# Expert down matrices in one 128-partition transfer of 6144 B rows instead of a 128- and a 96-partition transfer

## The chip, the core and the metric

The kernel runs on one core of a Trainium2 chip. The metric is the device time of one execution in microseconds, taken as the median of the runs. Beside it there is one execution taken by the hardware profiler, from which all rows below are read.

## What is computed

The input x has 8 sequences of 512 tokens with 512 features. Four sublayers follow one another, each on a layer norm of x and added to x: a selective scan, a mixture of experts, an attention, and the same mixture of experts again with the same weights. The mixture of experts is what the change touches:

```python
E, K, H, I = (64, 6, 512, 352); CAP = 64
...
g = jnp.einsum('ech,ehi->eci', buf, w_gate)      # buf: up to CAP tokens of each expert
u = jnp.einsum('ech,ehi->eci', buf, w_up)
y = jnp.einsum('eci,eih->ech', jax.nn.silu(g) * u, w_down)
out_slots = y[flat_i, slot] * (flat_w * valid)[:, None]
...
x = x + _L0_attn_a_ref(_layernorm(x), ...)       # selective scan
x = x + _L0_ffn_ref(_layernorm(x), ...)          # experts, m = 0
x = x + _L0_attn_b_ref(_layernorm(x), ...)       # attention
x = x + _L0_ffn_ref(_layernorm(x), ...)          # experts, m = 1
```

Each token is sent to 6 of 64 experts; beside them a shared expert (704 hidden features) works on all tokens. All numbers are 32-bit floats.

## The kernel before

One plan, a long list of steps written by planning functions, is walked by all five engines; each engine does the steps of the list that are its own, and semaphores hold them in step. The list has the stages scan (with the front of the first mixture beside it), expert loop m = 0, attention, and the front and the expert loop of m = 1.

An expert loop goes over 32 pairs of experts. For pair p TensorE does: `expert_up` (L1119; first the wait for the gate and up matrices of both experts, then a small transpose at L1127, then 32 matmuls at L1133), four transposes of the next pair's tokens (L1116), `expert_down` of pair p - 1 (L1148; 12 matmuls at L1159), the combining of its rows (L1172), and three transposes of the hidden features (L1145). After some pairs a piece of the shared expert follows, either a gate and up block (L1036 and L1057, eight matmuls each, or L1043 and L1045 for the last, narrower one) or a down tile (L1071 and L1077). In the first loop about every third pair has such a piece; in the second the pieces are more.

The weights of an expert are 352 x 512 numbers in each of gate, up and down, 704 KB each. They lie in a ring of 6 experts (m = 0) or 5 (m = 1). SyncE issues all their transfers, in the order of the list: the `w_up` step (L2077) loads gate and up, each with one transfer to 128 partitions of 5632 B, after TensorE is done with the up matmuls of the expert that held the ring place; the `w_down` step (L2088) loads the down matrix after the expert's down matmuls. The ring place for a down matrix is a tile of 128 partitions x 3 x 512. Rows 0 to 255 of the matrix fill blocks 0 and 1 in a first transfer (L2094, two rows of 2048 B for a partition), rows 256 to 351 fill 96 partitions of block 2 in a second (L2096). The matmuls read 128, 128 and `LAST_I` = 96 partitions of the three blocks. Each of the two transfers adds 16 to the semaphore `down_in` of the ring place, and `expert_down` waits for the later value (L1151 and L1152).

GpSimd gathers the tokens of a pair with an indirect transfer (L1908, three pairs ahead) and adds the pair's results to the output rows with another (L1918). Such adds are done strictly one behind the other: `wait_order` (L1871) holds each until the one before has landed. These transfers go through a queue of their own (q0); those of SyncE go through q1.

In `lay_out` (L2184) the host gives the expert matrices to the kernel as they are.

Of the kernel before, what the change touches and what calls it, by code (L numbers as in the profile page):

```python
# [15 lines left out]
P = 128  # L16
BATCH, SEQ, H = 8, 512, 512
# [7 lines left out]
E, TOPK, INTER, CAP = 64, 6, 352, 64  # L25
# [45 lines left out]
IC = 3  # L71
LAST_I = INTER - 2 * P
# [21 lines left out]
RING_W, RING_X, RING_Y = (6, 5), (3, 3), (4, 5)  # L94
# [492 lines left out]
class Program:  # L587
# [177 lines left out]
    def semaphores(self, stages):  # L765
        sig = self.counter
# [12 lines left out]
        for i, stage in enumerate(stages):  # L779
            products, takes = [], []  # L780
            for kind, *key in stage:
# [4 lines left out]
                elif kind == "pcopy":  # L786
# [38 lines left out]
                          where=lambda m, q, t, s=s: q < DIRECT[m] and (q * QT + t) % OUT[m] == s)  # L825
                      for s in range(max(OUT))]
        self.so_stored = [sig(f"so_out{s}", "so", by=16,
                              where=lambda m, q, t, s=s: q < DIRECT[m] and (q * QT + t) % OUT[m] == s)
# [3 lines left out]
                if i[0] == "give" or i[0] == "so" and i[2] >= DIRECT[i[1]] and i[3] == last_abreast(i[1], i[3])]  # L832
# [10 lines left out]
                              where=lambda m, q, s=s: q % 2 == s and (m, q) != LAST_BESIDE) for s in range(2)]  # L843
# [6 lines left out]
        self.xe_in = [sig(f"xe_in{s}", "gather", by=16, where=lambda m, p, s=s: p % RING_X[m] == s) for s in range(3)]  # L850
        self.up_in = [sig(f"up_in{r}", "w_up", parts=range(2), by=16,
                          where=lambda m, e, i, r=r: e % RING_W[m] == r) for r in range(max(RING_W))]
        self.down_in = [sig(f"down_in{r}", "w_down", parts=range(2), by=16,
                            where=lambda m, e, i, r=r: e % RING_W[m] == r) for r in range(max(RING_W))]
        self.gate_made, self.up_made = sig("gate_made", "up"), sig("up_made", "up")
        self.gated, self.hidden = sig("gated", "up"), sig("hidden", "up")
        self.flipped, self.hid_turned = sig("flipped", "flip"), sig("hid_turned", "flip")
# [69 lines left out]
def tensor_engine(p, eng):  # L927
    nc, bank, PE = p.nc, p.bank, Queue(eng)
# [219 lines left out]
    def expert_down(m, k):  # L1148
        ring, f, nw = p.rings[1 + 2 * m], p.ff[m], RING_W[m]
        out = bank[ring.bank("down", m, k)]  # L1150
        for e in (2 * k, 2 * k + 1):  # L1151
            PE.wait_ge(p.down_in[e % nw], m, e, 1)  # L1152
        PE.wait_ge(p.hid_turned, m, k)
        PE.wait_bank(ring, "down", m, k)
        for j in range(IC):
            n = P if j < IC - 1 else LAST_I
            for half in range(2):
                mine = slice(half * CAP, (half + 1) * CAP)
                i = nc.tensor.matmul(out[mine, :], f["hT"][k % 2][0:n, j, mine],  # L1159
                                     f["ring"][(2 * k + half) % nw][2][0:n, j, :], start=j == 0, stop=j == IC - 1)  # L1160
        i.then_inc(*ring.made.up("down", m, k))
# [73 lines left out]
    def attn_out(b, t):  # L1235
# [4 lines left out]
        for r in range(REP):  # L1240
# [4 lines left out]
    work = {"constants": constants, "barrier": barrier, "turn": turn, "bc": bc, "dtr": dtr, "dt": dt, "sum": y_sum,  # L1245
            "gate": gate, "gate_wide": gate_wide, "sg": shared_gate, "su": shared_up, "sd": shared_down, "fold": fold, "merge": merge,
            "lists": lists, "xturn": x_turn, "up": expert_up, "flip": flip, "down": expert_down,
            "give": combine, "proj": attn_project,
            "values": attn_values, "score": score, "pflip": probs_flip, "weigh": weigh, "wo": attn_out}
# [701 lines left out]
def sync_engine(p, eng):  # L1951
    nc, d, SP = p.nc, p.d, Queue(eng)
# [135 lines left out]
    def w_down(m, e):  # L2088
        f, nw = p.ff[m], RING_W[m]
        r = e % nw  # L2090
        dn = f["ring"][r][2]
        if e >= nw:
            SP.wait_ge(p.rings[1 + 2 * m].made, "down", m, (e - nw) // 2)
        nc.sync.dma_start(dn[:, 0:2, :], d["w_down"][e, 0:2 * P, :].rearrange("(j p) h -> p j h", p=P)).then_inc(  # L2094
            *p.down_in[r].up(m, e, 0))
        nc.sync.dma_start(dn[0:LAST_I, 2, :], d["w_down"][e, 2 * P:, :]).then_inc(*p.down_in[r].up(m, e, 1))  # L2096

    def route1(m, q):
        if (m, q) == LAST_BESIDE:
# [33 lines left out]
    def x3(b, t):  # L2133
        if t == QT - 1:
# [3 lines left out]
    work = {"constants": constants, "barrier": barrier, "sums": sums, "x_in": x_in, "scan_w": scan_w, "ff_w": ff_w,  # L2138
            "bc_out": bc_out, "bc_in": bc_in, "x1": x1, "xn_out": xn_out, "fetch": fetch, "so": so, "xt_in": xt_in,
            "pads": pads, "w_up": w_up, "w_down": w_down, "route1": route1, "turnover": turnover, "xa_in": xa_in,  # L2140
            "attn_w": attn_w, "x3": x3}
    for kind, *key in p.plan:
# [33 lines left out]
def rope_factor():  # L2176
    f = np.float32
    inv = f(10000.0) ** (f(-2.0) * np.arange(HEAD // 2, dtype=f) / f(HEAD))
    theta = np.arange(SEQ, dtype=f)[:, None] * inv[None, :]
    both = (np.cos(theta) + np.sin(theta)).astype(f)  # L2180
    return np.ascontiguousarray(np.tile(np.concatenate([both, both], axis=1).T, (P // HEAD, 1)))


def lay_out(inputs):  # L2184
    g = {k: np.asarray(v) for k, v in inputs.items()}
    heads = np.arange(HEADS * HEAD).reshape(4, 4, HEAD).transpose(1, 0, 2).ravel()
    c = np.ascontiguousarray
    return {
        "x": c(g["L0_attn_a_x"].reshape(T, H)),
        "wxT": c(g["L0_attn_a_W_x"].T), "wdtT": c(g["L0_attn_a_W_dt"].T),  # L2190
        "par": c(np.stack([g["L0_attn_a_b_dt"], g["L0_attn_a_D_param"]], 1).reshape(HC, P, 2).transpose(1, 0, 2)),
        "A_log": c(g["L0_attn_a_A_log"]),
        "wqT": c(g["L0_attn_b_Wq"][heads].T), "bq": c(g["L0_attn_b_bq"][heads].reshape(HC, P).T),
        "wkT": c(g["L0_attn_b_Wk"].T), "bk": c(g["L0_attn_b_bk"].reshape(P, 1)),
        "wvT": c(g["L0_attn_b_Wv"].T), "bv": c(g["L0_attn_b_bv"]),
        "woT": c(g["L0_attn_b_Wo"].T[heads]), "bo": c(g["L0_attn_b_bo"]),
        "gate_wT": c(g["L0_ffn_gate_w"].T),
        "w_gate": c(g["L0_ffn_w_gate"]), "w_up": c(g["L0_ffn_w_up"]), "w_down": c(g["L0_ffn_w_down"]),
        "sw_gate": c(g["L0_ffn_sw_gate"]), "sw_up": c(g["L0_ffn_sw_up"]), "sw_down": c(g["L0_ffn_sw_down"]),
        "rope": rope_factor(),  # L2200
    }
# [24 lines left out]
```

## Time and profile before

| | us |
|---|---|
| Median of 3 runs | 3056.68 |
| Lowest and highest run | 3055.64, 3058.74 |
| The profiled execution, its span | 3057.4 |
| TensorE matmuls busy | 2742.0 (90%) |
| VectorE, ScalarE, GpSimd busy | 1789.4, 1298.1, 1529.0 |
| DMA packets, bytes | 198955, 557.76 MB |
| w_down transfers | 128 of 512 KB and 128 of 192 KB |

The profiled execution's own time is its span; the median of the runs lies 0.7 us below it. The busy share of TensorE is high over the whole span, but it is an average over four stages with different limits, so the views below are read by stage. The share of the DMA engines is the mean of the core's 16 engines; where transfers of two queues overlap it can exceed 1. In the waits, "issue" stands for time in which an engine waited for nothing that the profile shows.

### The profile page before, as it was taken

How to read it: one execution, taken by the hardware profiler on the slowest of the kernel's cores; microseconds unless marked ns; L12 is line 12 of the kernel's file. 1: busy time of each engine (PE TensorE's matmuls, PEld its weight loads, DVE VectorE, ACT ScalarE, POOL GpSimd, SP SyncE). 2: the span in 40 equal slices, each digit the busy share in tenths (PEclk: the TensorE clock that was granted, in tenths of full speed). 3: DMA queues.
4: the chain of work that ended last, by engine and by line, in shares of the span. 5: the costliest groups of instructions: out<-in, count | busy, mean ns of one | idle time of the engine just before them, and what ended most of it. 6: DMA issues, size and time to landing. Idle time of an engine off the chain costs nothing.

```text
span 3057.4 us, 37567 instructions
## 1 busy us (share of the span) xinstructions
PE 2742.0 (90%) x13484; PEld 1445.2 (47%) x13484; DVE 1789.4 (59%) x3787; ACT 1298.1 (42%) x2689; POOL 1529.0 (50%) x944
## 2 busy tenths in 40 slices
PE   4668889898998879988868999999899999999998
PEld 2455555555555534333325555555544444444443
DVE  5899999999999742222236666665624444222222
ACT  4557576675866411110107666766722220111111
POOL 6999999999999702212125555555500001121211
PEclk7769999998998989989979999999999999999999
DMA  5344544545545479999960000000225323999997
GB/s 194 141 167 153 195 172 161 192 155 182 180 167 174 141 273 352 340 336 341 336 201 1 29 29 29 29 29 15 89 87 181 121 86 130 312 334 336 342 348 219
DMA packets 198955, 557.76 MB, mean 182 GB/s; under 512 B 24880, under 2 KB 26800, under 8 KB 198256
## 3 DMA queue, kind: packets, MB, share of 16 engines
q1 hardware_dynamic: 180624, 513.27, 48.7%
q0 software_dynamic: 17088, 40.90, 5.8%
q8 instruction: 106, 1.74, 0.2%
q10 hardware_dynamic: 1056, 1.18, 0.1%
q14 instruction: 81, 0.66, 0.1%
HBM read 479.50 MB, written 75.79 MB: 182 GB/s over the span
## 4 chain that ended last, share of the span: by engine, by line
PE 54%; DVE 3%; ACT 2%; POOL 2%; issue 2%; DMA 1%; POOLq 0%; SPq 0%; DVEq 0%; ACTq 0%
PE bank L1133 11%; PE bank L1159 5%; PE bank L1036 5%; PE bank L1057 5%; PE bank L1071 5%; PE bank L1184 5%; PE bank L1241 4%; PE bank L1218 3%; PE bank L1206 2%; PE bank L1230 2%; POOL arena L1940 2%; PE bank L1116 1%; PE bank L1172 1%; ACT arena L1763 1%; PE bank L1043 1%
## 5 line engine op out<-in xcount | busy, mean ns | idle before, releaser
L1844 POOL TENSOR_TENSOR arena<-arena 128x1024 f32<-128x1024 f32 x256 | 607.5, 2373 | 7.9 <-PE bank L986 5.0
L1692 ACT ACTIVATE bank<-arena 128x512 f32<-128x512 f32 x512 | 346.6, 689 | 317.6 <-DVE arena L1330 198.5
L986 PE MATMUL bank<-arena 128*128 128x128 f32 x2048 | 306.3, 303 | 146.1 <-POOL arena L1850 145.8
L1940 POOL TENSOR_TENSOR arena<-arena 128x2048 f32<-128x2048 f32 (+3 forms) x128 | 296.9, 2323 | 276.4 <-DVE arena L1560 276.3
L986 PEld LDWEIGHTS bank<-arena 128*128 128x128 f32 x2048 | 260.4, 156 | 231.7 <-POOL arena L1850 186.2
L1763 ACT ACTIVATE arena<-arena 128x256 f32<-128x256 f32 (+3 forms) x512 | 287.3, 566 | 148.8 <-DVE arena L1551 125.2
L1133 PE MATMUL bank<-arena 128*64 128x352 f32 x2048 | 343.1, 491 | 0.0
L1850 POOL TENSOR_TENSOR arena<-arena 128x512 f32<-128x512 f32 x256 | 333.8, 1304 | 17.5 <-DVE arena L1330 17.5
L1330 DVE TENSOR_TENSOR_SCAN arena<-bank,arena 128x512 f32<-128x512 f32 x256 | 310.7, 1214 | 26.5 <-POOL arena L1844 19.4
L1330 DVE TENSOR_TENSOR_SCAN bank<-bank,arena 128x512 f32<-128x512 f32 x256 | 308.4, 1205 | 0.0
L1057 PE MATMUL bank<-arena 128*128 128x512 f32 x640 | 288.3, 593 | 7.6 <-ACT arena L1719 7.6
L1908 POOL DMA_INDIRECT arena<-scratch_xn,arena x64 | 68.6, 1072 | 449.1 <-DVE arena L1519 215.4
L1036 PE MATMUL bank<-arena 128*128 128x512 f32 x640 | 290.6, 597 | 1.7 <-ACT arena L1664 1.7
L1071 PE MATMUL bank<-arena 128*128 128x512 f32 x640 | 286.3, 598 | 0.0
L1492 DVE TENSOR_TENSOR arena<-arena,bank 128x352 f32<-128x352 f32 x64 | 33.3, 521 | 354.8 <-issue 226.4
L1551 DVE CUSTOM_DVE_ANT_0 arena<-bank,arena 128x256 f32<-128x256 f32 (+3 forms) x512 | 220.9, 487 | 24.1 <-PE bank L1206 15.8
L1133 PEld LDWEIGHTS bank<-arena 128*64 128x64 f32 x2048 | 149.9, 146 | 160.8 <-issue 155.8
L1737 ACT ACTIVATE arena<-bank 128x352 f32<-128x352 f32 x64 | 29.7, 464 | 419.8 <-PE bank L1133 410.6
L1353 DVE TENSOR_TENSOR arena<-arena,bank 128x512 f32<-128x512 f32 x80 | 54.7, 683 | 246.1 <-PE bank L1057 245.3
L1057 PEld LDWEIGHTS bank<-arena 128*128 128x128 f32 x640 | 120.5, 190 | 160.1 <-issue 145.9
L1752 ACT ACTIVATE arena<-bank,arena 128x512 f32<-128x512 f32 x64 | 44.0, 687 | 349.1 <-PE bank L1159 326.9
L1334 DVE TENSOR_TENSOR arena<-bank,arena 128x512 f32<-128x512 f32 x256 | 177.0, 691 | 18.1 <-DVE bank L1330 0.5
(145 smaller groups left out, 4159.0 us busy)
## 6 DMA issues: line engine op xcount, KB each, us to landing
arena<-scratch_bc SPq DMA_DIRECT2D x128, 1024.0 KB, 5.4
arena<-in_w_gate SPq DMA_DIRECT2D x128, 704.0 KB
arena<-in_w_up SPq DMA_DIRECT2D x128, 704.0 KB
arena<-in_w_down SPq DMA_DIRECT2D x128, 512.0 KB
arena<-in_w_down SPq DMA_DIRECT2D x128, 192.0 KB
scratch_x<-arena SPq DMA_DIRECT2D x16, 1024.0 KB, 4.5
scratch_xn<-arena SPq DMA_DIRECT2D x15, 1024.0 KB, 4.1
arena<-scratch_x SPq DMA_DIRECT2D x44, 256.0 KB, 6.0
```

The lines of the kernel that those rows point to most:

```text
L986: i = nc.tensor.matmul(y[:, t * P:(t + 1) * P], w[:, n, t * P:(t + 1) * P], p.ident, is_transpose=True, start=False, stop=g == GROUPS - 1 ...
L1036: i = nc.tensor.matmul(out[:, :], f["swg"][:, c, j * P:(j + 1) * P], xnT[:, c, :], start=c == 0, stop=c == HC - 1)
L1057: i = nc.tensor.matmul(out[:, :], f["swu"][:, c, j * P:(j + 1) * P], xnT[:, c, :], start=c == 0, stop=c == HC - 1)
L1071: nc.tensor.matmul(out[:, :], f["shT"][:, j, t * P:(t + 1) * P], f["swd"][:, j, :], start=j == 0, stop=False)
L1133: i = nc.tensor.matmul(bank[1 + w][mine, 0:INTER], f["xeT"][k % 2][:, c, mine], f["ring"][(2 * k + half) % nw][w][:, c, :], start=c == 0, ...
L1330: nc.vector.tensor_tensor_scan(out=banks[n][:, :] if n else h[:, n, :], data0=banks[n][:, :], data1=h[:, n, :], initial=0.0, op0=ALU.mult, ...
L1551: nc.vector.tensor_tensor_reduce(out=p.sc[i % NSC][:, 0:width], in0=bank[c][:, 0:width], in1=p.amask[:, SEQ - width:], scale=-SCALE, scala ...
L1692: nc.scalar.activation(bank[p.da_bank(k, n)][:, :], block_of(p.dt, b, c), ACT.Exp, scale=p.alog[:, c, state:state + 1]).then_inc(*p.decaye ...
L1763: nc.scalar.activation(p.pr[n % 2][:, c, OFFSET[t]:OFFSET[t] + width], p.sc[i % NSC][:, 0:width], ACT.Exp, scale=-1.0, bias=p.nb[:, k % 2, ...
L1844: nc.gpsimd.tensor_tensor(out=p.hb[k % HB], in0=over(block_of(p.dtx, b, c), 1, NG), in1=p.bc[k // 2 % NBC][:, 0], op=ALU.mult).then_inc(*p ...
L1850: nc.gpsimd.tensor_tensor(out=h, in0=h, in1=p.bc[k // 2 % NBC][:, 1, 0, :], op=ALU.mult).then_inc(*p.weighted["pool"].up(k))
L1940: nc.gpsimd.tensor_tensor(out=own, in0=own, in1=over(p.rden[:, k % 2, :], 2, width), op=ALU.mult).then_inc(*p.divided.up(k))
```

## The change

The host pads each down matrix with 32 zero rows to 384 rows and lays it out by partition: for partition p the rows p, 128 + p and 256 + p stand behind one another, 6144 B. One transfer to 128 partitions then fills all three blocks of the ring place; partitions 96 to 127 of block 2 receive zeros, which no matmul reads. The matrix has 768 KB instead of 704. `down_in` gets one addition of 16 for an expert instead of two, and `expert_down` waits for it. Nothing moves in the list of steps.

```diff
-        self.down_in = [sig(f"down_in{r}", "w_down", parts=range(2), by=16,
-                            where=lambda m, e, i, r=r: e % RING_W[m] == r) for r in range(max(RING_W))]
+        self.down_in = [sig(f"down_in{r}", "w_down", by=16, where=lambda m, e, r=r: e % RING_W[m] == r)
+                        for r in range(max(RING_W))]
...
-            PE.wait_ge(p.down_in[e % nw], m, e, 1)
+            PE.wait_ge(p.down_in[e % nw], m, e)
...
-        nc.sync.dma_start(dn[:, 0:2, :], d["w_down"][e, 0:2 * P, :].rearrange("(j p) h -> p j h", p=P)).then_inc(
-            *p.down_in[r].up(m, e, 0))
-        nc.sync.dma_start(dn[0:LAST_I, 2, :], d["w_down"][e, 2 * P:, :]).then_inc(*p.down_in[r].up(m, e, 1))
+        nc.sync.dma_start(dn.rearrange("p j h -> p (j h)"), d["w_out"][e]).then_inc(*p.down_in[r].up(m, e))
...
+    down = np.pad(g["L0_ffn_w_down"], ((0, 0), (0, IC * P - INTER), (0, 0)))
+    full = down.reshape(E, IC, P, H).transpose(0, 2, 1, 3)
...
-        "w_gate": c(g["L0_ffn_w_gate"]), "w_up": c(g["L0_ffn_w_up"]), "w_down": c(g["L0_ffn_w_down"]),
+        "w_gate": c(g["L0_ffn_w_gate"]), "w_up": c(g["L0_ffn_w_up"]), "w_out": c(full.reshape(E, P, IC * H)),
```

## Rows read from the trace of the kernel before

**Rows 1.** The page, 40 equal slices of the span (76.4 us each): GB/s.

```profile
GB/s 194 141 167 153 195 172 161 192 155 182 180 167 174 141 273 352 340 336 341 336 201 1 29 29 29 29 29 15 89 87 181 121 86 130 312 334 336 342 348 219
```

**Rows 2.** Stretches: length; PE, PEld, DVE, ACT, POOL busy; PEclk, DMA share, GB/s.

```profile
1120.00:1146.00 26.00, 25.58 (x120) 11.29 (x118) 5.99 (x17) 3.06 (x6) 2.95 (x3) 0.92 0.55 204
1127.00:1546.00 419.00, 371.54 (x1831) 157.71 (x1830) 100.43 (x287) 49.70 (x97) 79.80 (x61) 0.93 1.03 337
1146.00:1266.00 120.00, 115.65 (x606) 49.96 (x602) 32.50 (x93) 17.01 (x33) 27.19 (x21) 1.00 1.04 350
1270.00:1550.00 280.00, 237.17 (x1138) 99.20 (x1136) 62.05 (x177) 29.63 (x58) 50.82 (x39) 0.90 1.04 335
2594.00:3032.00 438.00, 438.00 (x2074) 192.55 (x2071) 108.07 (x300) 54.23 (x105) 81.85 (x62) 1.00 1.00 327
```

**Rows 3.** Waits of TensorE, 1270 to 1550: total us, times, longest us.

```profile
PE bank L1127 <- issue: 38.2, 14, 4.6
```

**Rows 4.** The chain in order of time, parts of loop 1: start us, us, what.

```profile
1145.07 4.88 PE bank L1133 x32
...
1154.99 4.88 PE bank L1133 x32
...
1263.63 2.17 issue
...
1275.32 3.44 PE bank L1036 x8
1278.76 3.43 PE bank L1057 x8
...
1513.75 4.29 PE bank L1071 x10
...
1543.99 2.14 issue
1546.13 0.24 PE bank L1127
```

**Rows 5.** SyncE's DMA issues in order of time: start us, us, what.

```profile
1126.86 0.33 SPq L2085 DMA_DIRECT2D arena<-in_w_gate  x1
...
1339.29 4.56 SPq L2096 DMA_DIRECT2D arena<-in_w_down  x1
...
2146.51 1.64 SPq L2006 DMA_DIRECT2D arena<-in_sw_down  x2
...
2812.70 0.46 SPq L2096 DMA_DIRECT2D arena<-in_w_down  x1
```

**Rows 6.** Packets from 1083 and from 1085 us; then four stretches as in rows 2.

```profile
DMA packets 259, 0.72 MB, mean 414 GB/s; under 512 B 135, under 2 KB 135, under 8 KB 259
DMA packets 235, 0.48 MB, mean 381 GB/s; under 512 B 11, under 2 KB 11, under 8 KB 235
...
1083.00:1084.75 1.75, 1.75 (x5) 0.73 (x5) 1.66 (x4) 0.00 (x0) 0.00 (x0) 1.00 1.03 414
1085.00:1086.25 1.25, 1.25 (x5) 0.53 (x3) 1.21 (x2) 0.00 (x0) 0.00 (x0) 1.00 1.00 381
1086.50:1088.50 2.00, 2.00 (x6) 0.58 (x4) 1.97 (x5) 0.00 (x0) 0.00 (x0) 1.00 1.07 329
1471.00:1475.00 4.00, 4.00 (x12) 1.94 (x12) 0.00 (x0) 1.02 (x2) 0.13 (x1) 1.00 1.05 285
```

**Rows 7.** Stretches as in rows 2, while the shared down matrix is loaded.

```profile
2155.00:2157.00 2.00, 1.71 (x20) 1.34 (x18) 1.95 (x11) 1.79 (x7) 1.82 (x2) 1.00 1.03 386
2157.25:2158.50 1.25, 0.74 (x5) 0.51 (x6) 1.25 (x9) 1.25 (x5) 1.25 (x1) 1.00 0.90 172
```

**Rows 8.** DMA queues, 1127 to 1546 us: packets, MB, share of 16 engines.

```profile
q1 hardware_dynamic: 38168, 123.96, 86.1%
q0 software_dynamic: 6906, 16.77, 16.4%
```

**Rows 9.** Waits of SyncE, 2594 to 3032: total us, times, longest us.

```profile
SPq L2085 <- PE bank L1133: 228.1, 29, 13.2
```

## The prediction

> **What bounds the kernel now.** I read the page's slices first. The bytes moved per second stand at 336 to 352 GB/s in two stretches, about 1146 to 1530 us and 2600 to 3010 us, and lower nearly everywhere else [rows 1]. These are the two expert loops (m = 0 and m = 1), the only places where the changed matrices are loaded. The table by stage separates them [rows 2]. In the second loop TensorE is busy for 438.00 of 438 us at a granted clock of 1.00: whatever happens to the transfers there, the loop can't end earlier. In the first loop the DMA engines are as full (share 1.03 to 1.04), but TensorE is busy for only 237.17 of 280 us between 1270 and 1550, and its mean granted clock there is 0.90, a mix of its two levels (1.2 and 2.4 GHz), against 1.00 between 1146 and 1266. So loop 1 changes its limit at about 1266 us. The waits name it: L1127, the first TensorE instruction of an expert pair, which stands behind the waits for the gate and up matrices, lost 38.2 us in 14 waits put down to "issue" [rows 3]. A wait of that kind has no engine to blame; it is the weights that are late. The chain shows it pair by pair: an undisturbed light pair takes 1154.99 - 1145.07 = 9.92 us, and from 1263.63 us on most pairs have an "issue" of some 2 to 4 us ahead of L1127, the last one at 1543.99 [rows 4]. SyncE shows the other side of the full queue: the second w_down transfer of one expert took 4.56 us to issue at 1339.29, and 0.46 us in the second loop at 2812.70 [rows 5].
>
> So the price of the change is read from one place: the pace at which loop 1 gets its weights. The first loads that wait for a pair to be done (pair 3) are issued at 1126.86 [rows 5]; pair 31, the last, starts at 1546.13 [rows 4]. That is 419.3 us for 29 pairs, 14.46 us a pair.
>
> **Why a transfer's shape can matter there.** I cut the full stretches finely; the packet sizes tell which matrix was moving [rows 6]. From 1083 us 124 packets over 512 B carry nearly all of 0.72 MB, some 5.6 KB each: gate and up rows, at 414 GB/s with the engines full (share 1.03). From 1085 us 224 such packets carry 0.48 MB, some 2.1 KB each: w_down rows, at 381 GB/s (share 1.00). Then, as the end of w_down, its 96-partition part, meets the next gate matrix, the engines are still full (1.07) and carry only 329. In the saturated part of loop 1 such a stretch is wider: 1471 to 1475 carries 285 GB/s at share 1.05. Full engines with a third fewer bytes mean that packets take longer, and it is the neighbourhood of the 96-partition transfer in which they do.
>
> A second place shows the same thing without expert weights. The shared down matrix is also loaded in two forms: the 128-partition part moves at 386 GB/s between 2155 and 2157; then come two transfers to 64 partitions each, issued from 2146.51 [rows 5], and the rate drops to 172 GB/s at share 0.90 [rows 7]. So a transfer to fewer than 128 partitions runs at under half the rate while the engines stay occupied.
>
> The Trainium skill has a mechanism for it: "SBUF — State Buffer", section "Door 1: The DMA port swizzle", says that partitions reach SBUF through 16 ports, four by four, with partitions 32 apart sharing one. By that map rows 0 to 95 put 64 rows on eight ports and 32 on the other eight. The trace agrees as to the direction; which port a packet used no run here shows.
>
> **Part by part.**
> (a) *64 KB more for each expert.* 786,432 instead of 720,896 B, 128 times, 8.4 MB in all. At the stage's mean of 337 GB/s [rows 2] this is 0.19 us an expert, 0.39 a pair; at the 414 GB/s of undisturbed rows it is 0.16 and 0.32. It is included in (b).
> (b) *One 128-partition transfer.* No row of before shows 6144 B for a partition. The nearest is gate and up with 5632 B for each of 128 partitions, 414 GB/s [rows 6]; the far end is today's 329 to 285. I take 414, because the new transfer differs from that row by 512 B and in nothing else. A pair then costs: gate and up, 4 x 720,896 B = 2.88 MB at 414 GB/s, 6.97 us; down, 2 x 786,432 B = 1.57 MB, 3.80 us; gathers and scatter-adds on queue q0, 16.4% of 14.46 us [rows 8], 2.37 us. Sum 13.14; the shares of the queues overlap a little (1.03 in all, [rows 2]), so 12.75 us. For 29 pairs this is 370 us instead of 419, 49 us less. Against it: right after 1120 us the engines were only 0.55 full for 26 us [rows 2], because the ring waits for its first pairs; up to 12 us of the 419 is idle time that doesn't shrink, which leaves 37. I take the middle, 43 us.
> (c) *TensorE's floor.* Light pairs take 9.92 us [rows 4]. After pair 3 nine pairs also carry shared-expert work: four of them eight L1036 matmuls in 3.44 us and as many of L1057, some 6.5 us more; four have ten L1071 in 4.29 us and a little more, some 4.9; one some 4 [rows 4]. 28 x 9.92 + 26 + 20 + 4 = 328 us from pair 3's start at 1155: pair 31 could start at 1483, 63 us earlier. With 43 us less the weights are there at some 1503, so they stay the later of the two, and 63 us is the most that the change can give.
> (d) *What follows loop 1.* From pair 31's start to the attention stage the chain is the last pair and its scatter-adds; it moves as a whole. No gain is given back there.
> (e) *Loop 2.* SyncE waits there 228.1 us for L1133 to free ring places [rows 9]: the loads are ahead of TensorE, and TensorE never waits. Faster loads give nothing; cost and gain 0. If the cover goes (the loads slower by (a)), at most 0.39 x 30 = 12 us come out.
> (f) *One issue and one semaphore target fewer.* 128 issues of 0.46 us [rows 5] leave SyncE. In loop 2 SyncE waits anyway, and in loop 1 its long issues are the full queue's time, counted in (b). TensorE's wait has one value instead of the later of two; nothing is queued behind it that wasn't. The zeros land in partitions 96 to 127 of the third block, which no matmul reads. All 0.
>
> Sum: 3057.4 - 43 = 3014.4 us for a profiled execution. The median of the runs (3056.68) lies 0.7 below that span, so 3013.7; I say 3014.
>
> **The rivals.**
> *Slower: bytes, not shape, are the limit.* If the full stretches stand at a ceiling of the memory, 64 KB more is simply 64 KB more: 0.39 us a pair, 29 pairs, 11 us in loop 1, and from 0 to 12 in loop 2 as its lead is used up. Time 3056.7 + 11 to 23; I put it at 3069. It decides if no stretch can hold much more than the 337 to 350 of the loops. For it: both loops end up at nearly the same rate whatever TensorE does (335 and 327, [rows 2]). Against it: stretches at 414 in the middle of the loads [rows 6]. The Trainium skill speaks for this rival: "DMA: Bandwidth & Descriptors", section "Specifications", gives some 358 GB/s as a core's share of the memory. By it the sum would be the 3069 of this rival; the 414 of the trace, on one core, is above it, and I go by the trace.
> *No change: the slow stretches belong to the step from one expert to the next.* If the first rows of a new expert's gate are slow to read by themselves, the new transfer keeps the slow stretch, and w_down costs 0.786 MB / 414 = 1.90 us instead of 0.721 / 381 = 1.89. Time 3057. For it: the 329 stretch does contain that step. Against it: the 64-partition transfers are slow with no expert involved [rows 7].
> *Half.* Both causes share, or engines that drift apart disturb each other even when all transfers reach 128 partitions: some 20 us, 3037.
>
> **How the numbers follow.** Forecast: 0.64, from 2993 (floor of (c)) to 3030. Half: 0.14, 3030 to 3051. No change: 0.10. Slower: 0.12. A measurement here can tell about 0.2%, 6.1 us, from no change. So faster 0.78, same 0.10, slower 0.12. The range reaches from the floor, 2993, to the end of the half case, 3051, and leaves out the last two cases.
>
> **What would show it.** Right: some 28,700 packets fewer (224 for each of 128 transfers) and 8.4 MB more; 29 pairs of loop 1 at 12.5 to 13.2 us; L1127's waits in loop 1 well under 38 us and the clock there near 1.00; stretches under 300 GB/s gone or rare; loop 2 still 438 us. The slower rival would show the same 335 to 350 GB/s with more bytes to move, and TensorE's first waits in loop 2. The no-change rival would show the dip to some 300 GB/s at each new expert's gate, with the down rows ahead of it at 400. What would make me wrong upwards: a limit that I don't see behind the loads, above all the scatter-adds that GpSimd issues one behind the other.

## The result and the profile after

The changed kernel takes 3016.1 us (median of 4 runs, 3010.3 to 3022.3), the kernel before beside it 3057.7 us: a ratio of 0.987, interval 0.985 to 0.990. That is 41.6 us faster. The forecast was 3014 us. The profiled execution's span went from 3057.4 to 3010.0 us. In two more sets of runs, further down, the ratio of the same kernel was 0.986 (0.985 to 0.988) and 0.987 (0.984 to 0.990).

First the table by stage of the kernel after, to be laid beside [rows 2] (stretch, length, busy time of PE, PEld, DVE, ACT, POOL, then granted clock, DMA share, GB/s):

```profile
1127.00:1499.00 372.00, 356.48 (x1828) 152.15 (x1827) 98.77 (x283) 49.69 (x97) 79.85 (x61) 0.97 1.02 388
1270.00:1500.00 230.00, 216.97 (x1110) 91.82 (x1108) 60.01 (x171) 29.62 (x58) 49.69 (x38) 0.96 1.03 393
2546.00:2985.00 439.00, 439.00 (x2078) 192.93 (x2077) 108.40 (x300) 54.47 (x105) 82.13 (x62) 1.00 0.93 335
```

The engines that move the weights of loop 1 are as full as before (1.02 to 1.03), but they carry 388 GB/s where they carried 337. So a packet of the same bytes takes less of an engine's time. TensorE is busy for 94% of 1270 to 1500, after 85%, and its mean granted clock there rose from 0.90 to 0.96, nearer to its upper level of 2.4 GHz. In loop 2 the DMA share fell from 1.00 to 0.93, at 335 GB/s after 327, and TensorE is busy all the time in both kernels.

The waits of TensorE in 1270 to 1500 (total us, times, longest), beside [rows 3], and those of SyncE in loop 2, 2546 to 2985, beside [rows 9]:

```profile
PE bank L1127 <- issue: 9.0, 5, 3.2
```

```profile
SPq L2085 <- PE bank L1133: 290.6, 29, 14.2
```

L1127 waits 9.0 us for weights instead of 38.2. That is 29.2 of the 46.3 us by which loop 1 got shorter (the table of experiments has its lengths). Most of the rest is TensorE's pace: between the starts of pair 3 and pair 31 the 896 matmuls of L1133 take 147.4 us after 160.7, at a mean granted clock of 0.97 after 0.93. The 32 of a pair take 4.88 us when nothing held them up, but 7.78 us at 1345.19, right behind the longest wait (3.24 us); from 1460 to 1464, around another wait, the granted clock was 0.53, near the lower level of 1.2 GHz. So a wait for weights cost more than its own length. SyncE waits for TensorE even longer than before in loop 2, which says the same from the other side: faster loads there only wait longer for a place.

The chain of loop 1 (start us, us, what), to be laid beside [rows 4]:

```profile
1153.73 0.20 PE bank L1127
...
1498.12 0.04 issue
1498.16 0.65 PE bank L1172 x4
1498.82 0.20 PE bank L1127
```

Pair 3 starts at 1153.7, pair 31 at 1498.8. There is no wait for weights ahead of pair 31; the "issue" of 2.14 us is gone. SyncE's issues (start us, us, what), beside [rows 5], and from the view of the DMA the packets of the whole span and the rate in 40 slices of 0.5 us from 1480 to 1500:

```profile
1125.80 0.33 SPq L2085 DMA_DIRECT2D arena<-in_w_gate  x1
...
1320.37 5.65 SPq L2094 DMA_DIRECT2D arena<-in_w_out  x2
```

```profile
DMA packets 168234, 566.13 MB, mean 188 GB/s; under 512 B 22832, under 2 KB 24752, under 8 KB 167536
...
GB/s 428 428 419 411 455 421 431 326 300 323 333 322 335 404 405 414 457 431 402 419 439 417 417 439 417 414 305 304 329 309 322 364 435 416 418 414 441 455 418 418
```

SyncE is held up again by a full queue (4.47 us for two issues at 1271.09, 5.65 at 1320.37). TensorE then waits for weights five times between 1341 and 1461, the 9.0 us above; its last two pairs wait for nothing. So the loads still limit part of the loop, at a higher rate. In the slices the rate is above 400 GB/s except in two dips to between 300 and 364. By the packet records q0 takes 35 to 55% of the engines' time in these dips and next to nothing between them (14% over the 20 us). Stretches like that of 285 GB/s [rows 6] are gone: of the 4 us stretches between 1146 and 1546 a quarter lay under 300 GB/s before; after the change, between 1146 and 1498, the slowest has 325.

The packet records of the trace tell the same packet by packet. Mean time of one packet on SyncE's queue in loop 1, ns, from the records of each trace:

| kernel | stretch, us | gate and up, 5632 B | w_down |
|---|---|---|---|
| before | 1146 to 1545 | 242.6 | 108.4 (2048 B) |
| after | 1146 to 1498 | 218.3 | 238.5 (6144 B) |
| 128 rows (first experiment) | 1146 to 1500 | 219.8 | 86.7 (2048 B) |
| two halves (third experiment) | 1200 to 1600 | 320.8 | 386.4 (6144 B) |

The gate and up matrices, which the change doesn't touch, take a tenth less time for a packet after it. And their time depends on what moves beside them. I took those gate and up packets that have no packet of the other queue near (none starting within 0.5 us), in the stretches of the table. Before, those that start within 0.3 us of a w_down packet take 263 ns on average and the others 222; after, 216 and 217; in the two halves 359 and 223. So the w_down packets of the slow kernels go with slow packets of other transfers at the same moment, and not all through the loop.

### The profile page after: what moved, and what is told of

Same layout as the page of the kernel before. It is cut to its first block, busy times and chain, and to the rows that moved or that the text cites. A ratio compares the mean times of both kernels' runs of the same rounds, so it can differ in the third digit from the quotient of the medians.

```text
span 3010.0 us, 37439 instructions
## 1 busy us (share of the span) xinstructions
PE 2721.4 (90%) x13484; PEld 1435.5 (48%) x13484; DVE 1790.6 (59%) x3787; ACT 1298.4 (43%) x2689; POOL 1529.4 (51%) x944
## 4 chain that ended last, share of the span: by engine, by line
PE 54%; ACT 3%; DVE 2%; POOL 2%; DMA 1%; issue 1%; POOLq 0%; SPq 0%; DVEq 0%; ACTq 0%
PE bank L1133 10%; PE bank L1159 5%; PE bank L1071 5%; PE bank L1036 5%; PE bank L1057 5%; PE bank L1184 5%; PE bank L1241 4%; PE bank L1218 3%; PE bank L1206 2%; PE bank L1230 2%; POOL arena L1940 2%; PE bank L1116 1%; PE bank L1172 1%; ACT arena L1763 1%; PE bank L1043 1%
## 5 line engine op out<-in xcount | busy, mean ns | idle before, releaser
L1133 PE MATMUL bank<-arena 128*64 128x352 f32 x2048 | 327.2, 474 | 0.0
L1133 PEld LDWEIGHTS bank<-arena 128*64 128x64 f32 x2048 | 144.6, 140 | 150.0 <-issue 145.9
```

The lines of the kernel that those rows point to most:

```text
L1133: i = nc.tensor.matmul(bank[1 + w][mine, 0:INTER], f["xeT"][k % 2][:, c, mine], f["ring"][(2 * k + half) % nw][w][:, c, :], start=c == 0, ...
```

## The experiments

The runs of one kernel scatter by up to 25 us, and a part of that lies ahead of loop 1, which none of the kernels touches: pair 3 starts between 1154 and 1164 us from profile to profile. So beside the times I use two lengths from each trace that hold this part off: from the start of pair 3 to that of pair 31 in loop 1, and from pair 1 to pair 31 in loop 2 (starts of L1127). Loop 2 agrees to 0.1 us between traces, and loop 1 of the changed kernel to 0.4. Where loop 1 waits a lot it scatters more: the run "loop 2 alone" has the loop 1 of the kernel before, and took 387.2 us for it where the kernel before took 391.4. In those kernels a difference of 4 us between two traces shows nothing. The kernel before took 3056.4 to 3057.7 us beside the kernels below, and all ratios are to the one beside.

| kernel | w_down's transfers | time, us | loop 1, pairs 3 to 31 | loop 2, pairs 1 to 31 |
|---|---|---|---|---|
| before | 128 x 4096 B, 96 x 2048 B | 3057.7 | 391.4 | 438.7 |
| after (three profiles) | 128 x 6144 B | 3016.1, 3013.3, 3014.8 | 345.1, 345.1, 344.7 | 438.7 |
| 128 rows | 128 x 4096 B, 128 x 2048 B | 3018.1 | 352.8 | 438.7 |
| long packets alone | 128 x 4096 B, 96 x 2048 B | 3050.5 | 382.8 | 438.7 |
| two halves | 64 x 6144 B, 64 x 6144 B | 3277.5 | 516.8 | 530.2 |
| loop 2 alone | as before; 128 x 6144 B in loop 2 | 3054.1 | 387.2 | 438.7 |
| no zeros | 128 x 5632 B | 3003.4 | 337.3 | 438.7 |
| 112 rows | 128 x 4096 B, 112 x 2048 B | 3066.8 | 400.6 | 438.7 |
| even and odd | 64 x 6144 B, 64 x 6144 B | 3015.2 | 345.3 | 438.7 |
| spread, no zeros | 64 and 32 x 6144 B, 32 x 4096 B | 3006.5 | 337.4 | 440.6 |

Bytes for a partition and number of partitions; in the kernel before, the one with 128 rows and the one with 112 the 4096 B come as two packets of 2048 B.

My theory was that the transfer to 96 partitions makes all engines around it slow. The rivals were the length of the packets, the number of transfers, and the step to the next expert.

**128 rows: reach alone.** The smallest edit that only changes the reach of the second transfer:

```diff
-        nc.sync.dma_start(dn[0:LAST_I, 2, :], d["w_down"][e, 2 * P:, :]).then_inc(*p.down_in[r].up(m, e, 1))
+        nc.sync.dma_start(dn[0:P, 2, :], d["w_down"][e, 2 * P:, :]).then_inc(*p.down_in[r].up(m, e, 1))
...
+    down = np.pad(g["L0_ffn_w_down"], ((0, 0), (0, 2 * P + P - INTER), (0, 0)))
```

> The kernel before with one thing changed: the last 96 rows are padded to 128 zero-filled rows, so the second w_down transfer also reaches 128 partitions. Still two transfers, still packets of 2048 B, 768 KB an expert. Theory (a transfer that reaches only 96 partitions slows all engines around it): nearly the whole gain; w_down rows at the 381 GB/s of undisturbed 2048 B packets cost 2.06 us an expert instead of 1.90, 0.33 us a pair, 9 us more than the changed kernel: 3019 to 3030 us, stretches under 300 GB/s gone. Rival (long packets bring the gain): no gain, 64 KB more: 3057 to 3069 us. Rival (fewer transfers and waits bring it): 3057 us. Rival (the step to the next expert is slow by itself): 3057 us.

It took 3018.1 us, ratio 0.987 (0.986 to 0.989), just under the 3019 to 3030 that were expected. Its stretch in loop 1 and its wait in 1146 to 1506:

```profile
1270.00:1500.00 230.00, 212.97 (x1074) 89.83 (x1072) 56.94 (x162) 28.52 (x56) 48.05 (x37) 0.94 1.04 386
```

```profile
PE bank L1127 <- issue: 13.3, 9, 3.0
```

386 GB/s with packets of 2048 B, two transfers and 64 KB more for each expert. Loop 1 lost 38.6 of its 391.4 us by reach alone (34 by the 387.2 of the other trace); that settles the three rivals as main causes. Loop 1 of the changed kernel is another 7.7 us shorter, which is what the longer packets and the single transfer add (9 us had been worked out). The times of the two kernels, 3018.1 and 3013.3 to 3016.1 us, don't resolve that.

**Long packets alone.** The complement: longer packets without the reach.

```diff
-        nc.sync.dma_start(dn[:, 0:2, :], d["w_down"][e, 0:2 * P, :].rearrange("(j p) h -> p j h", p=P)).then_inc(
+        nc.sync.dma_start(dn[:, 0:2, :].rearrange("p j h -> p (j h)"), d["w_two"][e]).then_inc(
             *p.down_in[r].up(m, e, 0))
-        nc.sync.dma_start(dn[0:LAST_I, 2, :], d["w_down"][e, 2 * P:, :]).then_inc(*p.down_in[r].up(m, e, 1))
+        nc.sync.dma_start(dn[0:LAST_I, 2, :], d["w_last"][e]).then_inc(*p.down_in[r].up(m, e, 1))
...
```

> The kernel before with longer packets alone: blocks 0 and 1 laid out by partition and loaded with 4096 B for each of 128 partitions, the last 96 rows as before in a transfer to 96 partitions. No zeros, 704 KB. Theory (96 partitions are the cause): the slow stretches stay, 3047 to 3060 us. Rival (long packets): two thirds of the matrix move in longer packets, so half or more of the 42 us comes: 3025 to 3036 us.

3050.5 us, ratio 0.998 (0.997 to 0.999), loop 1 at 382.8 us. The slow stretches stay:

```profile
1270.00:1540.00 270.00, 233.02 (x1138) 98.28 (x1134) 60.44 (x172) 30.09 (x59) 51.33 (x40) 0.91 1.04 341
```

```profile
PE bank L1127 <- issue: 31.5, 13, 4.4
```

The rate is 341 GB/s against 335 before, and against 339 in the run "loop 2 alone", whose loop 1 loads as before. Long packets give some 4 to 9 us, a fifth of the gain at most.

**Two halves.** If a transfer that reaches only a part of the partitions is the cause, the change can be made to hurt with the same bytes and the same packets:

```diff
...
-        nc.sync.dma_start(dn.rearrange("p j h -> p (j h)"), d["w_out"][e]).then_inc(*p.down_in[r].up(m, e))
+        for i in range(2):
+            half = slice(i * P // 2, (i + 1) * P // 2)
+            nc.sync.dma_start(dn[half].rearrange("p j h -> p (j h)"), d["w_out"][e, half]).then_inc(
+                *p.down_in[r].up(m, e, i))
```

> The changed kernel, its one transfer cut into two of 64 partitions each (0 to 63 and 64 to 127), each with 6144 B for a partition; same bytes, same packets. Theory (partitions that a transfer doesn't reach are the cause): each half runs at some 172 GB/s, the rate of the shared matrix's 64-partition transfers, so w_down takes 4.57 us an expert instead of 1.90; a pair needs some 18 us of transfers, both loops wait for them: 3150 to 3280 us. Rivals (packet length, or the number of zeros and bytes): as the changed kernel, 3010 to 3025 us. Rival (two transfers instead of one): 3057 us.

3277.5 us, ratio 1.072 (1.069 to 1.075), at the upper end of the range that the 172 GB/s of [rows 7] had given. One stretch of each loop, then TensorE's waits in 1160 to 1690 and in 2700 to 3270:

```profile
1270.00:1550.00 280.00, 186.33 (x874) 77.78 (x871) 46.85 (x134) 22.90 (x45) 40.75 (x31) 0.81 1.03 267
2750.00:3200.00 450.00, 399.43 (x1757) 171.37 (x1756) 90.40 (x251) 47.94 (x92) 73.25 (x55) 0.94 1.03 283
```

```profile
PE bank L1127 <- issue: 141.9, 23, 9.2
...
PE bank L1127 <- issue: 34.4, 10, 6.8
PE bank L1159 <- issue: 29.5, 15, 3.5
```

Full engines carry 267 and 283 GB/s, and loop 2 now waits for its weights too. The table of packets shows that the gate and up packets, whose transfers are as before, took 320.8 ns instead of 218.3, and the numbers below that table show that they are slow while w_down moves (359 ns) and hardly else (223): the slow transfer slows its neighbours. On which engine a packet ran stands in no record. This also answers the rival that the step to the next expert is slow by itself: that step is the same here and in the changed kernel.

**Loop 2 alone.** The new transfer only where TensorE is the bound:

```diff
...
+        if m == 1:
+            nc.sync.dma_start(dn.rearrange("p j h -> p (j h)"), d["w_out"][e]).then_inc(*p.down_in[r].up(m, e, 0))
+            return
...
```

> The change in expert loop m = 1 alone; loop m = 0 loads as before. Theory (loop 2 is bound by TensorE, which never waits for weights): no change, 3051 to 3063 us, loop 2 still 438 us. Rival (loop 2 or its front also gains, or its SyncE does): faster than 3050 us, up to half of the 42 us, 3036 us.

3054.1 us, ratio 0.999 (0.998 to 1.001): no change. Loop 2, then the waits of loop 1 in 1146 to 1541:

```profile
2585.00:3025.00 440.00, 440.00 (x2075) 193.51 (x2076) 107.20 (x296) 54.62 (x105) 81.25 (x61) 1.00 0.93 337
```

```profile
PE bank L1127 <- issue: 37.4, 12, 5.5
```

In loop 2 the engines' share falls to 0.93 as in the changed kernel, and the loop's length stays 438.7 us to the tenth. Half of the changed transfers are worth nothing in time.

**No zeros: the price of the padding.** The zeros are 8.4 MB that nobody needs. This run moves nearly as few bytes as the kernel before: after the first transfer of a ring place it leaves out the last 128 columns of the third block, zeros or not, so it prices the bytes and isn't a kernel to use.

```diff
-        nc.sync.dma_start(dn.rearrange("p j h -> p (j h)"), d["w_out"][e]).then_inc(*p.down_in[r].up(m, e))
+        n = IC * H if e < nw else 2 * H + 384
+        nc.sync.dma_start(dn.rearrange("p j h -> p (j h)")[:, 0:n], d["w_out"][e, :, 0:n]).then_inc(*p.down_in[r].up(m, e))
```

> The changed kernel with 5632 B for each partition instead of 6144 in every transfer but the first of a ring place, so the 8 MB that the zeros add are gone again (the last 128 columns of block 2 keep what the earlier expert left there, so later experts use a wrong corner of their down matrix; the work is the same). Prices the padding alone. Theory (loop 1 is still bound by the rate of the loads): 64 KB less at 414 GB/s, 0.16 us an expert, 0.32 a pair, 29 pairs: 7 to 9 us less than the changed kernel, 3003 to 3011 us. Rival (loop 1 is bound by TensorE or the scatter-adds after the change): as the changed kernel.

> The changed kernel, unaltered, on the same chip as the three beside it: 3010 to 3022 us by what was measured.

3003.4 us, ratio 0.983 (0.982 to 0.984), against 3013.3 us, 0.986 (0.985 to 0.988), for the changed kernel beside it: some 10 us less. Loop 1 is 7.8 us shorter, and its stretch and wait (1146 to 1492) are:

```profile
1270.00:1490.00 220.00, 210.81 (x1105) 89.61 (x1103) 60.26 (x172) 29.40 (x58) 48.29 (x38) 0.98 1.03 391
```

```profile
PE bank L1127 <- issue: 5.2, 4, 1.8
```

The rate is the same (391 GB/s, 393 in the changed kernel), so 64 KB less is 64 KB less: with reach out of the way, loop 1 still gets shorter with the bytes. The rival by which TensorE or the scatter-adds had taken over falls.

**112 rows and even and odd: which reach.** The first pads to 112 rows, the second takes every second partition in the third experiment's place:

```diff
-        nc.sync.dma_start(dn[0:LAST_I, 2, :], d["w_down"][e, 2 * P:, :]).then_inc(*p.down_in[r].up(m, e, 1))
+        nc.sync.dma_start(dn[0:112, 2, :], d["w_down"][e, 2 * P:, :]).then_inc(*p.down_in[r].up(m, e, 1))
...
-            half = slice(i * P // 2, (i + 1) * P // 2)
+            half = slice(i, P, 2)
```

> As the run with the padding to 128 rows, but padded to 112: the second transfer reaches 112 partitions, 7 for each DMA engine instead of 8. 64 partitions of the lower and 48 of the upper half are reached, nearly even. Theory in the form 'uneven reach is the cause': most of the gain, 3018 to 3032 us. Theory in the form 'an engine that leaves its own eight partitions is the cause': little of it, 3040 to 3057 us. Rival (packet length): 3050 us.

> As the run with two halves, but one transfer takes the even and the other the odd partitions: again two transfers to 64 partitions, 6144 B each, but both reach all of the 128 partitions' range evenly. Theory in the form 'uneven reach': near the changed kernel, 3010 to 3035 us. Theory in the form 'any transfer that isn't to 128 partitions': as the two halves, 3270 us.

112 rows took 3066.8 us, ratio 1.003 (1.002 to 1.005), slower than the kernel before and above every range that had been given for it; even and odd 3015.2 us, 0.987 (0.985 to 0.989), the same as the changed kernel. The stretch and the wait of the first (1150 to 1557), then the stretch of the second, whose L1127 waits 10.8 us between 1150 and 1502:

```profile
1270.00:1545.00 275.00, 226.45 (x1093) 94.97 (x1095) 58.94 (x168) 28.52 (x56) 49.64 (x38) 0.89 1.05 334
```

```profile
PE bank L1127 <- issue: 46.9, 16, 5.0
```

```profile
1270.00:1500.00 230.00, 215.52 (x1110) 91.56 (x1108) 60.77 (x174) 28.57 (x56) 48.06 (x37) 0.96 1.03 392
```

So it is neither the number of partitions (64 are as good as 128 when every second one is taken) nor an even share of the two halves of the partitions (112 rows put 64 and 48 there, and are no better than 96). What the fast transfers have in common, and the slow ones lack, is that each of the sixteen aligned groups of eight partitions (0 to 7, 8 to 15 and so on) gets the same number. Evenness alone doesn't explain all of it: 112 rows fill 14 of the groups and 96 only 12, yet 112 weren't better. A stricter form fits that too: cut into sixteen equal shares, in order, a fast transfer has its k-th share in the k-th group; with 96 (six each), 112 (seven each) and 64 in a row (four each) most shares cross a border or lie in another group. That would fit engines that work best on one group each. It is inferred, and no run separates the two forms: which engine wrote which partition stands in no record of the trace. The Trainium skill has a rule near to it: "DMA: Bandwidth & Descriptors", section "The descriptor swizzle", has each engine of a 128-partition transfer write one SBUF port. Its sets are not my groups: each has four partitions and the four that lie 32 further on. Every second or every fourth partition takes an equal part of the sets of either kind, so these runs don't tell which sets count, and they don't test the section's table of engines.

**Spread, no zeros.** From the last three runs a version follows that drops the zeros and keeps the groups: hidden features are spread so that of four neighbouring partitions three hold three rows and one holds two.

```diff
+        rows = dn.rearrange("p j h -> p (j h)")
+        for i, some in enumerate((slice(0, P, 2), slice(1, P, 4), slice(3, P, 4))):
+            n = (IC - 1) * H if i == 2 and e >= nw else IC * H
+            nc.sync.dma_start(rows[some, 0:n], d["w_out"][e, some, 0:n]).then_inc(*p.down_in[r].up(m, e, i))
...
+        spread = f["hid"].rearrange("p (g k) -> p g k", k=12)[:, :, 0:11]
...
+            own = f["hid"].rearrange("p (c j) -> p j c", j=IC)[:, j, :]
+            i = nc.tensor.transpose(bank[3][:, j * PAIR:(j + 1) * PAIR], own, p.ident)
```

> A version without the zeros that keeps every DMA engine's share even: hidden features are spread so that 3 of 4 partitions hold three rows of the down matrix and every fourth holds two; three transfers, 6144 B to the 64 even partitions, 6144 B to 32, 4096 B to the last 32 (6144 the first time in a ring place, which sets the zeros once). 704 KB an expert, as before the change. The product of gate and up is written in groups of 11 with a gap of one, and the last transposes read with a step of 3. Theory (even reach, and bytes as the run with 5632 B showed): 3001 to 3010 us, some 10 less than the changed kernel. Rival (cutting the transfer in three costs what the bytes give, or the stepped reads cost TensorE time in loop 2): 3013 us or more.

> The changed kernel on the same chip as the version beside it: 3010 to 3020 us.

3006.5 us, ratio 0.984 (0.982 to 0.987), beside 3014.8 us, 0.987 (0.984 to 0.990), for the changed kernel. By the times alone the two can't be told apart, since the intervals overlap. By the traces loop 1 is 7.3 to 7.7 us shorter (337.4 us), as without zeros. Loop 2 is 1.9 us longer (440.6), where TensorE is the bound: its transposes at L1145 take 314 ns each with the stepped reads, after 301 for the full ones and 272 for the narrower third one, some 2 us over the loop. The loop 1 stretch, in which L1127 waits little (6.4 us between 1150 and 1494):

```profile
1270.00:1490.00 220.00, 210.70 (x1108) 91.42 (x1106) 61.16 (x175) 28.52 (x56) 48.04 (x37) 0.99 1.03 391
```

## Why the prediction was right

*The place.* Only loop 1 could gain. Loop 2 kept its 438.7 us in every kernel but the two halves and the spread one, and the change in loop 2 alone gave nothing. Step (e) held, down to the cover: in the two halves, where loads became slower by far more than (a), the cover went and loop 2 lost 91.5 us.

*The mechanism.* Reach to 96 partitions as the cause was the forecast; the run with 128 rows shows it alone worth 34 to 39 us of loop 1, with 64 KB more to move. The second place in the trace that had spoken for it, the shared matrix's 64-partition transfers at 172 GB/s [rows 7], gave the time of the two halves, 3150 to 3280 us, against 3277.5 measured.

*The size.* Step (b) had 12.75 us a pair from 414 GB/s and a gain of 37 to 49 us, 43 taken. By the same two points as before, first load at 1125.80 and pair 31 at 1498.82, it is 373.0 us for 29 pairs, 12.86 us each; from pair 3 to pair 31 the loop is 46.3 us shorter. The row for gate and up was the right nearest row: undisturbed, a packet of 5632 B takes 215 ns and one of 6144 B 234 (medians of the records), the same rate within 1%. The idle time at the start stayed as assumed (share 0.59 after 0.55 between 1120 and 1146). That the forecast came within 2 us or so is in part luck: the middle of 37 and 49 was a choice, loop 1 got 42 to 46 us shorter depending on the trace of before, and the runs scatter by more than that.

*The floor.* Step (c) put TensorE's own end for pair 31 at 1483; the changed kernel is 16 us above it, the one without zeros took 337.3 us with 5.2 us of waits left, so some 332 where 328 had been worked out. The 328 are reckoned at the full clock; between 1270 and 1490 that kernel had 0.98.

*What follows loop 1.* From pair 31 of loop 1 to pair 1 of loop 2 it is 1047.4 us before and 1047.5 after: nothing was given back, as (d) says.

*The rivals.* Bytes as the limit: wrong for the kernel before, since 64 KB more made it faster, but right for the kernel after, where 64 KB cost 7.8 us of loop 1 (9 by 0.32 us for 29 pairs). A rival can be wrong only because another limit stands in front of it. The 358 GB/s of the Trainium skill ("DMA: Bandwidth & Descriptors", "Specifications") that had been weighed for it are passed by the 388 of a whole loop. No change: refuted by the run with 128 rows and by the halves. Half: not needed; what is left of slow slices comes with the other queue.

*The signs.* The bytes rose by 8.4 MB as forecast, but 30,721 packets fell away and not some 28,700: the count had left out packets of 4 B, of which there are 2048 fewer, 16 for each of the 128 issues saved. The clock of loop 1 came to 0.97, not quite the "near 1.00".

The point of the forecast that was argued from too little is the form of the mechanism. That "a transfer to fewer than 128 partitions runs at under half the rate" is wrong as it stands: 64 partitions taken every second one cost nothing. And by the port map of the Trainium skill that I quoted ("SBUF — State Buffer", "Door 1: The DMA port swizzle"), 112 rows would have been nearly as good as 128; they were no better than 96. The forecast needed neither, since the new transfer is one to all 128.

## What to carry to other kernels

Where the DMA engines are full, divide the bytes by the time in short stretches and ask which transfer is moving when the rate dips: full engines at a third less than their best rate were a matter of shape here, not of bytes. Give each transfer all 128 partitions, or every second or fourth of them (the patterns that these runs tried), even at the price of zeros: here 9% more bytes in one matrix bought 15% more rate for all. And price a faster load only in the loop that waits for it: the same change was worth 42 to 46 us in one loop and nothing in the other.

## What the runs showed of the hardware that was not expected

- A transfer to an awkward set of partitions slows the packets of other transfers beside it: 5632 B packets took 218 ns on average in the loop with 128-partition transfers alone, 243 in that with the 96-partition one and 321 in that with the halves of 64 in a row; close to w_down packets they took 216, 263 and 359.
- 64 partitions taken every second one are as fast as 128 (345.3 us of loop 1 against 345.1), and 112 in a row are no better than 96 (400.6 against 387.2 to 391.4, with 32 KB more for each expert, which at 391 GB/s is an estimated 5 us of it).
- Packet length matters little here: with w_down in 2048 B packets to 128 partitions the stretch of loop 1 moved 386 GB/s, with 6144 B packets 393. The packets themselves took 86.7 and 238.5 ns on average.
- A wait for weights costs TensorE more than its length: behind waits of 1.2 to 3.2 us the next 32 matmuls of L1133 took 6.2 to 7.8 us instead of 4.88 (the changed kernel, at 1345, 1409, 1422 and 1461 us).
